# Score blocks back to back in both cross-attentions, with PSUM as a ring of three pairs of banks

## The edit

The seven-bank ring of single banks becomes a ring of three pairs of banks (2-3, 4-5, 6-7 in the first; 0-1, 2-3, 6-7 in the second). One exp and one row maximum now read two banks, 128 x 1024. On PE the four blocks of scores of a round follow one another, and then the four weighings. The transposes of the maxima get bank 1 for themselves, the sums of squares of the second cross-attention bank 5.

```diff
-        RING0 = (4, 5, 6, 7, 1, 2, 3)
-        RING1 = (7, 0, 1, 2, 5, 3, 6)
+        DUOS0, DUOS1 = (2, 4, 6), (0, 2, 6)
+        DUO = HX // 2
...
+        def duo0(t, slot):
+            at = DUOS0[(8 * t + slot) % 3]
+            return bank[:, at:at + 2, :]
+        def duo1(t, slot):
+            at = DUOS1[(4 * t + slot) % 3]
+            return bank[:, at:at + 2, :]
...
# scores(t, par)
+                        if mh == 0 and j % 2 == 0:
+                            if par == 0 and j == 0:
+                                await_count(pe, S["max_ready"], DUO * t)
                             elif par == 0:
+                                await_count(pe, S["e_ready"], DUO * (t - 3) + 3)
+                            elif j == 0:
+                                await_count(pe, S["max_ready"], DUO * t + 2)
                             else:
+                                await_count(pe, S["e_ready"], DUO * (t - 2) + 1)
                         mm = nc.tensor.matmul(
+                            duo0(t, 4 * par + j // 2)[:, j % 2, mh * D:mh * D + D],
...
# scores_T(t, par), first cross-attention
+                        if half == 0 and j % 2 == 0:
+                            if par == 0 and j == 0:
+                                await_count(pe, S["e_ready"], DUO * b)
                             elif par == 0:
+                                await_count(pe, S["max_ready"], min(DUO * t + 1, DUO * NB))
+                            elif j == 0:
+                                await_count(pe, S["e_ready"], DUO * b + 2)
                             else:
+                                await_count(pe, S["max_ready"], min(DUO * t + 3, DUO * NB))
...
# a round on PE, first cross-attention
                     scores(t, 0)
                 if 2 <= t < NB + 2:
                     scores_T(t, 0)
+                if t < NB:
+                    scores(t, 1)
+                if 2 <= t < NB + 2:
+                    scores_T(t, 1)
                 if t >= 3:
...
                     weigh(pe, t - 3, 0, 0, 0)
-                if t < NB:
-                    scores(t, 1)
-                if t >= 3:
                     weigh(pe, t - 3, 0, 1, 0)
-                if 2 <= t < NB + 2:
-                    scores_T(t, 1)
-                if t >= 3:
-                    pe.wait_ge(S["e_ready"], HX * (t - 3) + 8)
+                    pe.wait_ge(S["e_ready"], DUO * (t - 3) + 4)
                     weigh(pe, t - 3, 1, 0, 0)
                     weigh(pe, t - 3, 1, 1, 0).then_inc(S["pv_done"], 1)
                 if t < NB:
                     maxima(t)
...
# exps: two of 128 x 1024 in place of four of 128 x 512
-                nc.scalar.activation(c_e[:, b % 2, par, j, :], bank[:, banks[j], :], ACT.Exp,
+                nc.scalar.activation(c_e[:, b % 2, par, 2 * i:2 * i + 2, :], banks[i], ACT.Exp,
                                      scale=scale).then_inc(cross["e_ready"], 1)
...
# row_max: the same for the reduction; attend and the statistics stay between the maxima
                 nc.vector.tensor_reduce(
-                    c_max[:, t % 2, par, :, at:at + 1],
-                    bank[:, ring0(t, 8 * par + j), :].rearrange("p (a m) -> p a m", a=2),
+                    c_max[:, t % 2, par].rearrange("p a (k c) -> p k a c", c=32)[
+                        :, 2 * i:2 * i + 2, :, at],
+                    duo0(t, 4 * par + i).rearrange("p k (a m) -> p k a m", a=2),
...
# scores_T(t, par), second cross-attention (c = NB + b)
+                        if half == 0 and j % 2 == 0:
+                            if par == 0 and b:
+                                pe.wait_ge(S["e_ready"], DUO * (c - 1) + 2 + j // 2)
+                            elif j == 0 and b:
+                                pe.wait_ge(S["e_ready"], DUO * c)
+                            elif par == 1 and j == 2:
+                                pe.wait_ge(S["e_ready"], DUO * c + 1)
...
# a round on PE, second cross-attention
                     scores_T(t, 0)
+                if 2 <= t < NB + 2:
+                    scores_T(t, 1)
                 if t < NB:
...
+                    nc.tensor.matmul(bank[:, 5, :], table("group_ones"), c_sq[:, :],
...
                     weigh(pe, t - 3, 0, 0, 4)
                     weigh(pe, t - 3, 0, 1, 4)
-                if 2 <= t < NB + 2:
-                    scores_T(t, 1)
-                if t >= 3:
...
                     weigh(pe, t - 3, 1, 0, 4)
                     weigh(pe, t - 3, 1, 1, 4).then_inc(S["pv_done"], 1)
```

More of the change, by code:

```diff
@@ L739, in scores @@
                     for j in range(4):
-                        if mh == 0:
-                            if par == 0 and j < 2:
-                                await_count(pe, S["max_ready"], HX * (t - 1) + 7 + j)
+                        if mh == 0 and j % 2 == 0:
+                            if par == 0 and j == 0:
+                                await_count(pe, S["max_ready"], DUO * t)
                             elif par == 0:
[L744 to L748, removed]
+                                await_count(pe, S["e_ready"], DUO * (t - 3) + 3)
+                            elif j == 0:
+                                await_count(pe, S["max_ready"], DUO * t + 2)
                             else:
-                                await_count(pe, S["e_ready"], HX * (t - 2) + 1)
+                                await_count(pe, S["e_ready"], DUO * (t - 2) + 1)
                         mm = nc.tensor.matmul(
-                            bank[:, ring0(t, 8 * par + j), mh * D:mh * D + D],
+                            duo0(t, 4 * par + j // 2)[:, j % 2, mh * D:mh * D + D],
                             head_rows(c_qm[:, t % 2, par, mh * 128:mh * 128 + 128], j),
@@ L755, in scores @@
                             tile_position=(32 * j, 0))
-                        if mh == 1:
+                        if mh == 1 and j % 2 == 1:
                             mm.then_inc(S["s_in_psum"], 1)
@@ L764, in scores_T @@
                     for j in range(4):
[L765 to L769, removed]
+                        if half == 0 and j % 2 == 0:
+                            if par == 0 and j == 0:
+                                await_count(pe, S["e_ready"], DUO * b)
                             elif par == 0:
-                                await_count(pe, S["max_ready"], min(HX * t + 1, HX * NB))
-                            elif j < 3:
-                                await_count(pe, S["e_ready"], HX * b + 2 + j)
+                                await_count(pe, S["max_ready"], min(DUO * t + 1, DUO * NB))
+                            elif j == 0:
+                                await_count(pe, S["e_ready"], DUO * b + 2)
                             else:
-                                await_count(pe, S["max_ready"], min(HX * t + 5, HX * NB))
+                                await_count(pe, S["max_ready"], min(DUO * t + 3, DUO * NB))
                         mm = nc.tensor.matmul(
-                            bank[:, ring0(t, 4 + 8 * par + j), half * D:half * D + D],
+                            duo0(t, 2 + 4 * par + j // 2)[:, j % 2, half * D:half * D + D],
                             head_rows(c_k[:, b % 4, par, half * 128:half * 128 + 128], j),
@@ L780, in scores_T @@
                             tile_position=(32 * j, 0))
-                        if half == 1:
+                        if half == 1 and j % 2 == 1:
                             mm.then_inc(S["sT_in_psum"], 1)
             def maxima(t):
-                pe.wait_ge(S["max_ready"], HX * t + HX)
+                pe.wait_ge(S["max_ready"], DUO * t + DUO)
+                await_count(pe, S["mx_ready"], t)
                 for par in range(2):
@@ L788, in maxima @@
                         mm = nc.tensor.transpose(
-                            bank[:, ring0(t, 16), par * D + mh * 128:par * D + mh * 128 + 128],
+                            bank[:, 1, par * D + mh * 128:par * D + mh * 128 + 128],
                             c_max[:, t % 2, par, mh, :], ident)
@@ L802, in cross0_tensor @@
                     scores_T(t, 0)
+                if t < NB:
+                    scores(t, 1)
+                if 2 <= t < NB + 2:
+                    scores_T(t, 1)
                 if t >= 3:
                     pe.wait_ge(S["vT_ready"], 2 * (t - 2))
-                    pe.wait_ge(S["e_ready"], HX * (t - 3) + 4)
+                    pe.wait_ge(S["e_ready"], DUO * (t - 3) + 2)
                     if t == 3:
@@ L821, in cross0_tensor, with exps @@
                     maxima(t)
[L823 to L827, removed]
+        def exps(act, b, c, par, banks, scale):
+            for i in range(2):
+                act.wait_ge(cross["sT_in_psum"], DUO * c + 2 * par + i + 1)
+                if i == 0:
                     await_count(act, cross["pv_done"], c - 1)
-                nc.scalar.activation(c_e[:, b % 2, par, j, :], bank[:, banks[j], :], ACT.Exp,
```

(61 more changed lines are left out.)

## The program it belongs to

```python
# first: q = layernorm(x), k = v' = context; h = 8, 16 rows a head
qh = q.reshape(b * h, 16, 256); kh = k.reshape(b * h, 16, 256); vh = v.reshape(b * h, 16, 256)
qk = jnp.einsum('bdm,bdn->bmn', qh, kh) * 16 ** -0.5      # 256 x 256 for each head
sm = jax.nn.softmax(qk, axis=-1)
ret = jnp.einsum('bmn,bcn->bcm', sm, vh)
# second: the same with unit-length columns and a fixed factor
qn, kn = _l2norm(qh, axis=-2), _l2norm(kh, axis=-2)
sm = jax.nn.softmax(5.0 * jnp.einsum('bhdq,bhdk->bhqk', qn, kn), axis=-1)
out = jnp.einsum('bhqk,bhdk->bhdq', sm, vh)
```

## Baseline

| | us |
|---|---|
| time, median of 3 (1116.53 to 1121.21) | 1116.91 |
| the profiled execution's own time | 1108.27 |
| span of its profile | 1106.1 |
| PE busy | 893.8 (81%) |
| DVE busy | 637.1 (58%) |
| ACT busy | 426.1 (39%) |
| first cross-attention, about | 248 to 395 of the span |
| second cross-attention, about | 768 to 882 of the span |

### One profiled run, no edit

The page is one execution under the profiler, slowest core; times in us unless marked ns, Lnnn a source line. Parts: engine busy times, 40 slices in busy tenths (PEclk is TensorE's granted clock), DMA queues, the critical chain, the costliest instruction groups (busy, mean ns, idle before and its releaser), DMA issues.

```text
span 1106.1 us, 21564 instructions
## 1 busy us (share of the span) xinstructions
PE 893.8 (81%) x7168; PEld 562.5 (51%) x7168; DVE 637.1 (58%) x1901; ACT 426.1 (39%) x1113; POOL 326.4 (30%) x495
## 2 busy tenths in 40 slices
PE   2899899779999978750776266676999799999998
PEld 1566666646555545430443143343555456666665
DVE  4788887555566428980333476675555345554554
ACT  1344444305555632210223022233888633333333
POOL 2000002144556411776001777643455300000000
PEclk9999999869999989975998566666999989999999
DMA  4000000014110400000575733310111000000000
GB/s 142 1 1 1 1 0 1 1 45 144 33 31 27 128 1 14 28 5 17 171 228 168 189 64 60 57 29 19 41 40 40 6 1 11 10 9 9 9 9 20
DMA packets 51300, 50.18 MB, mean 45 GB/s; under 512 B 8369, under 2 KB 47831, under 8 KB 51218
## 3 DMA queue, kind: packets, MB, share of 16 engines
q1 hardware_dynamic: 45074, 39.45, 11.7%
q0 software_dynamic: 6144, 9.67, 4.7%
HBM read 40.48 MB, written 15.73 MB: 51 GB/s over the span
## 4 chain that ended last, share of the span: by engine, by line
PE 29%; issue 13%; POOL 6%; DVE 4%; ACT 1%; DVEq 0%; DMA 0%; POOLq 0%
PE bank L1698 11%; PE bank L1710 6%; PE bank L725 5%; POOL g_y L1646 4%; PE bank L1006 3%; PE bank L1025 2%; PE bank L1687 1%; POOL rstd L438 1%; POOL xp_dram L1342 1%; PE bank L1729 1%; DVE bn L427 1%; ACT c_e L829 0%; DVE x_sb L1608 0%; POOL f_rstd L1663 0%; PE bank L1722 0%
## 5 line engine op out<-in xcount | busy, mean ns | idle before, releaser
L829 ACT ACTIVATE c_e<-bank 128x512 f32<-128x512 f32 x256 | 131.8, 601 | 83.4 <-PE bank L776 62.8
L1698 PE MATMUL bank<-wgu,h_all 128*128 128x512 f32 (+1 forms) x320 | 139.5, 559 | 0.0
L873 DVE TENSOR_REDUCE c_max<-bank 128x2 f32<-128x512 f32 x128 | 83.0, 682 | 60.9 <-PE bank L751 60.9
L438 POOL TENSOR_TENSOR rstd<-moments,minus_half 128x1 f32<-128x1 f32 x80 | 48.0, 600 | 206.1 <-DVE moments L432 205.6
L1802 DVE SCALAR_TENSOR_TENSOR m_sig<-bank,l_p,m_sig 128x128 f32<-128x128 f32 x144 | 44.6, 347 | 97.6 <-ACT m_sig L1757 97.6
L1646 POOL DMA_INDIRECT g_y<-y_dram,m_slot x64 | 66.0, 1031 | 101.4 <-issue 99.2
L1757 ACT ACTIVATE m_sig<-bank,l_p 128x128 f32<-128x128 f32 x144 | 45.8, 364 | 101.5 <-PE bank L1698 101.5
L1342 POOL DMA_INDIRECT xp_dram<-h_all,m_slot x64 | 63.1, 986 | 55.0 <-issue 53.9
L1710 PE MATMUL bank<-wdn,h_all 128*128 128x256 f32 x288 | 74.7, 379 | 0.0
L1698 PEld LDWEIGHTS bank<-wgu,h_all 128*128 128x128 f32 x320 | 55.4, 193 | 33.9 <-issue 31.9
L725 PE MATMUL bank<-c_e,c_vT 128*32 128x256 f32 x1024 | 68.5, 385 | 4.7 <-DVE c_att L861 4.5
(11 more groups left out here) (232 smaller groups left out, 1909.7 us busy)
## 6 DMA issues: line engine op xcount, KB each, us to landing
wgu<-in_W_gu SPq DMA_DIRECT2D x32, 256.0 KB, 3.0
c_ctx<-in_context SPq DMA_DIRECT2D x32, 128.0 KB, 2.2
c_vT_in<-in_contextT SPq DMA_DIRECT2D x32, 128.0 KB, 2.2
wdn<-in_W_down SPq DMA_DIRECT2D x32, 128.0 KB, 3.2
xp_dram<-g_y SPq DMA_DIRECT2D x5, 512.0 KB
d_x<-xp_dram SPq DMA_DIRECT2D x32, 80.0 KB, 2.7
y_dram<-d_y SPq DMA_DIRECT2D x32, 80.0 KB, 2.1
x_sb<-in_x SPq DMA_DIRECT2D x4, 512.0 KB, 6.7
```

The source lines that it names most:

```text
L438: nc.gpsimd.tensor_tensor(rstd[:, bass.ds(b, 1)], moments[:, b, 1:2], minus_half[:, 0:1], ALU.pow).then_inc(ready or rstd_ready, 1)
L829: nc.scalar.activation(c_e[:, b % 2, par, j, :], bank[:, banks[j], :], ACT.Exp, scale=scale).then_inc(cross["e_ready"], 1)
L873: nc.vector.tensor_reduce(c_max[:, t % 2, par, :, at:at + 1], bank[:, ring0(t, 8 * par + j), :].rearrange("p (a m) -> p a m", a=2), AX.X, ...
L1698: mm = nc.tensor.matmul(bank[:, 2 + par, 0:w], l_hT[:, (u - 2) % HBUF, t, :], wgu[:, 2 * i:2 * i + len(pair_experts(i)), t, :], start=(t = ...
```

## A guess before measuring

TensorE (PE) was taken to set the pace in both cross-attentions. Longer rounds, +36 us in the first and +27 us in the second, sum to +63, taken as +60: 1177 us, range 1156 to 1202.

## Measured

Slower: a run takes 6.9% more time than it did.

The changed kernel took 1195.7 us (median of 4, 1186.42 to 1199.57) against 1116.72 us before (median of 4). The ratio is 1.0693, 95% interval 1.0616 to 1.077: about 79 us slower. The two profiled executions lie further apart than the medians, 1108.27 us before and 1199.57 us after, with spans of 1106.1 and 1197.8 us.

A forecast was written before the change was run, and what follows sets the result against it.

The forecast's parts named there:

- what little was expected: Both cross-attentions: half of the exps and row maxima go, which wait for PE, and about four switches, some 0.1 us each.
- The step: Second cross-attention: first exp 1.94 us into the round, pair done at 2.85; round about 8.7, +1.75 over 15 or 16, +27 us.
- a term that was too long: First cross-attention: a round of about 12.2 us, 2.6 more, over some 14 full rounds +36 us.
- The chain of waits: First cross-attention: second pairs wait for whole-pair reads; restart near 2.6, third block's reduction from 5.6, fourth block ends near 8.0 us.
- The sum: Both cross-attentions: +36 us in the first and +27 us in the second, +63 us, taken as +60.
- The strongest counter-argument: Both cross-attentions: PE runs ahead, reads overlap, 0.4 us a round saved in first, 0.2 in second; 1108 us; faster 0.04.

## Review

### Why the prediction was right

**The main cause.** The change moved the weighings from between the blocks of scores to the end of the round, so that VectorE and ScalarE had to empty the banks while TensorE (PE) waited, instead of while it worked on weighings. Of the 92 us between the two profiles, 37 lie in thirteen rounds of the first cross-attention and 38 in thirteen of the second; of these 75 us, some 48 are longer rounds at full clock and 27 a lower clock of PE. With the new order alone, on single banks, the kernel took 1164.12 us against 1113.44, 51 us more; with the pairs of banks alone, in the old order, 1125.66, 12 us more; with both, the ratio is 1.0693, some 77 us on the same base. In the changed kernel PE stood idle in three waits of 0.90, 0.42 and 0.53 us in a round of the first and in one of 1.42 us in a round of the second, where it had one of 0.34 and none. The full-clock rounds grew by more than that, 2.08 us against 1.51 and 1.74 against 1.42; where the rest lies was not taken apart. That PE waits for the reads was shown by letting each maximum and exp read only half of its pair: the wait behind a maximum fell from 0.90 to 0.36 us as the maximum fell from 1.23 to 0.69, and full-clock rounds fell from 11.70 to 10.12 us in the first and from 8.68 to 8.25 in the second. There 0.98 of the 1.42 us stayed, since ScalarE got to the exp as late as ever.

**Direction and reasoning held.** The prediction said that PE sets the pace, that everything the change makes cheaper on VectorE and ScalarE is not what PE waits for, and that each score block's second pair would wait for a whole pair to be read. It said 1177 us, 1156 to 1202; measured were 1195.7. The wide instructions did save what little was expected: two exps of two banks take 1.94 us where four of one took 2.06, and two maxima 2.45 where four took 2.57. That is 0.1 us in engines that wait for PE for several us in each round.

**Second cross-attention: right at full clock.** The step was that the first exp of a round starts 1.94 us after the round's start because ScalarE first works out the inverses, and the last pair of the odd block has to wait for it. A round was to grow from 6.94 to 8.7 us; it was 8.68 where the clock held. With the new order on single banks it was 8.73, so there the ring of pairs costs nothing and the order all of it.

**First cross-attention: a term that was too long.** A round was put at 12.2 us, and was 11.70 at full clock. The chain of waits was in the main as described, but its links were too long. It has one wait that the prediction does not name: the first pair of the odd scores waited 0.42 us for the second maximum. The second pair of the even `scores_T` resumed 2.46 us into the round and not at 2.6. The first pair of a block reached ScalarE 0.78 us after the block resumed and not about 1.0, and the third block's first pair was being reduced at 5.18 us and not 5.6; the four weighings and the transposes took 4.18, as the estimate of 4.2 had it. That is some 7 us too much over 14 rounds.

**The term that was missing: the clock.** The sum knew only idle time. In the trace of before, the granted clock was 1.00 in the steady rounds of both stages. In the changed kernel it was 0.93 over the steady rounds of the first and 0.83 over those of the second: four of thirteen rounds took 14.29 instead of 11.70, about 10 us, and in the second nearly every round had a stretch at 1.2 in place of 2.4 GHz and took 10.32 instead of 8.68, about 17 us over twelve rounds. In such a stretch (granted clock 0.50) sixteen passes of a weighing took 1.94 us and not 1.07. With a matmul that nobody reads put into each wait, the clock was 1.00 in both, the long rounds were gone, and the two stages took 29 us less, at nearly unchanged full-clock rounds of 11.64 and 8.68. With the reads halved, the same order and nothing in the waits, it was 1.00 too. So the lower clock came with PE's waits, and not from the order of the matmuls as such. Of the whole kernel's time only 15 to 18 us came back with the added matmuls, because what lies between the steady rounds of the two stages was 12 us longer in that kernel, some 8 of it in first and last rounds in which the added matmuls ran as well.

The Trainium skill, page "TensorE: Matmul & The Clock Gate", section "A second HAM failure mode: psum-queue depth-cycling", tells of such a case in another kernel: cycling through PSUM banks, PE idles briefly between groups of matmuls so often that its clock goes back and forth between its two levels. By that page the matmuls at full clock are as fast as elsewhere, and the throughput is lost to the clock's falls and recoveries. This case's traces agree: sixteen passes of a weighing took 1.07 us at full clock before and after, and 1.94 in the stretches at the lower level.

**How close the sum came, and how much of that is luck.** The sum was +63 us, of which the prediction took +60. With the two errors, 7 us too much for the first cross-attention and 27 missing for the clock, it would have been +83; measured were +79. That the rest comes out so small is not a merit of the sum: it counted 15 or 16 longer rounds in the second cross-attention, where twelve were steady (some 6 us too much), and left out the first and last rounds of both (some 7 us). Without the lower clock the time would have been about 1169 us, 8 under the forecast. The measured 1195.7 lies within the range of 1156 to 1202 because the range is wide, and not because it had foreseen the clock.

**The strongest counter-argument** had been that PE would run far enough ahead to hide the reads. It could not: the four score blocks of a round need eight pairs of banks and there are three, so from the second pair of the second block on, each pair is one that was written in this same round.

**What stays open.** Of the difference between the two profiles some 16 us lie outside the thirteen rounds. About 7 of them are in the first and last rounds of the two cross-attentions, 4.3 in the last rounds of the first alone (22.1 us for 17.8 from the last transposes to the start of the last weighing). The others are in stages that the change does not touch, 5.1 before the first cross-attention and 3.2 between the two; such stretches differ by several us among all the kernels that were run, and why was not found out.

### What to carry to other kernels

Work that the bottleneck engine does between two blocks hides the readers of its output. Before grouping like with like, write down for each buffer who reads it and what the bottleneck does meanwhile, and follow one round through the ring. A wider read saved only 0.12 us in 2.06 on the reader here, and it frees the buffer later; on a chain that waits for the buffer it is a loss (10.50 us for 9.62 a round). And a short idle time can cost more than its own length, when the clock falls with it: with the new order on single banks, a round with a wait of 0.99 us lost 1.64 us more, in those rounds in which the clock fell.

### What the runs showed of the hardware that was not expected

Short waits were enough to lose the clock: in the changed kernel no idle time of PE in a steady round was longer than 1.42 us, and the granted clock over the second cross-attention was 0.83. One matmul of 512 columns in each of these waits, which left 0.35 us of idle time, brought it to 1.00.

The length of the wait alone does not tell. In the second cross-attention with halved reads, every round had a wait of 0.98 us and the clock was 1.00. With the new order on single banks, waits of 0.98 us went with five rounds in a row at full clock, 8.73 us each; the rounds behind them had waits of 0.98 and 0.99 us, the granted clock there was 0.84, and they took 10.37. What made the difference was not found out.
